# Graph kernel: sort keys kept by tile inside a chunk, and two ReLU outputs written in tile order

## The chip, the core and the metric

One core of a Trainium2 chip runs the whole program. The metric is device time of one execution in microseconds; the kernel before takes 4498.09 us (median of three runs, 4494.44 to 4501.6).

The engines are TensorE (PE, with its weight loads listed as PEld), VectorE (DVE), ScalarE (ACT), GpSimd (POOL) and SyncE (SP). Each works through its own list of instructions in order and waits for semaphores that the others raise.

## The reference

Four graph layers run one after the other over 100000 nodes with 64 features and 25000 edges (`src`, `dst`; sorted by `dst`). Each normalises its input by row, applies ReLU and adds its result to its input (pre-norm residual). What they compute, in short:

```
layer 0:  q = relu(agg(h) @ W3.T + b3) @ W4.T;  out = agg(q) + b4      # agg: degree-normalised sum over edges and self loop
layer 1:  out = expm(-t L) h                                           # 4 substeps x 20 Taylor terms over the edges
layer 2:  out = relu([sum, max, mean of the edge attributes, u] @ W1 + b1) @ W2 + b2
layer 3:  out = max over edges of relu([x_i, x_j - x_i] @ W.T + b)
```

The edges arrive ordered by `dst`. Layers 1 and 2 also need them grouped by `src`, so the kernel sorts them: each edge's place is the number of edges with a smaller `src`, plus the number of earlier edges with the same `src`.

## The kernel before

25000 edges are 50 chunks of 500. A chunk is 125 partitions x 4 edges: edge `4 p + u` of a chunk lies in partition p, tile u (`P` = 125, `U` = 4, `CE` = 500). A "tile" u is thus every fourth edge of the chunk. Where a chunk lies along the free axis, in edge order, `lane(a, u)` picks tile u as every fourth word, and `by_lane` views a row of words so that it can be walked tile by tile.

The setup stage (lines 263 to 548) loads weights and indices, builds histograms of `src` and `dst` over 125 x 800 counters, and writes tables to DRAM. Its longest list is POOL's: 200 indirect gathers of `x` rows (line 360). Near its end PE transposes `hi` (the high digit of `src`, `src // 800`) at line 421, DVE copies the result (line 548), and SP stores it as `hi_rows`, in edge order (line 326).

The first chunk loop (lines 872 to 1079) does two things at once for every chunk. It computes layer 0's first half: POOL gathers `x[dst]` and two sets of `node_words` (12 indirect gathers of 125 rows each per chunk, lines 884 to 891, through the helper at line 704), DVE normalises them, PE multiplies by W3 and W4, ACT applies ReLU. And it sorts, with the helper class `Sort`:

- `load`: SP broadcasts the chunk's `src` (from the input, int32, edge order) and `hi` over 125 partitions.
- `keys`: DVE makes `hiT`, the one-hot of `hi` by partition, 125 x 500.
- `one_hot(i)`, for each of the four tiles: DVE makes two one-hots (lines 783, 784), then compares each edge's key with those of tiles 0 to i of its chunk, times a mask `earlier`, and sums (line 787): 125, 250, 375 and 500 elements for i = 0 to 3.
- `select(i)` and `add`: PE multiplies `hiT` of tile i, as weights, by the running table `place` (line 821), and adds the chunk's one-hots to that table.
- `position(i)`: DVE picks the place (line 799).

In this loop `ZL` is the ReLU of the edges' own part of layer 0 (line 1011): ACT reads 128 x 500 words of a PSUM bank in edge order and writes them in edge order; PE then takes tile u of it as weights, every fourth word (line 1067). ACT's list has, ahead of this ReLU, copies of indices for the gathers three chunks on (line 987), which wait until the words of the next chunk are gathered.

`Z` in layer 2's loop (lines 1929 to 2060) is the same pattern: ReLU at line 2028, weights by `lane` at line 2057. PE's next transposes there wait for `l_attr`, which ACT loads, and ACT's own next step copies `l_ixe` behind the landing of the scatter of two chunks before (line 2031).

The order on every engine is written out by hand in `turn` functions; `pipeline` unrolls them in pairs of chunks. Nothing plans or reorders them.

## Time and profile before

| | us |
|---|---|
| median of three runs | 4498.09 |
| the profiled execution | 4499.09 |
| its span, first to last instruction | 4497.4 |
| PE busy | 2786.3 (62%) |
| DVE busy | 2978.1 (66%) |
| ACT busy | 982.4 (22%) |
| POOL busy | 3258.0 (72%) |

The span goes through stages: setup up to 360 us, the first chunk loop up to some 1360 us, second half of layer 0 up to about 1870 us, then the Taylor terms with the node work beside them, layer 2's loop from 3290 to 3670 us, and layer 3 to the end. Busy shares over the whole span mix these. A stage's limit is read from its own waits: an engine that is idle only for "issue" in a stage waits for nobody there.

In a row of the timeline the first number is the start in us from the span's start, the second the length in us; "[0.30 <-issue]" is the engine's idle time ahead of it and what ended it. A group shows total busy us and mean ns of one instruction.

### The profile page before, as it was taken

How to read it: one execution, taken by the hardware profiler on the slowest of the kernel's cores; microseconds unless marked ns; L12 is line 12 of the kernel's file. 1: busy time of each engine (PE TensorE's matmuls, PEld its weight loads, DVE VectorE, ACT ScalarE, POOL GpSimd, SP SyncE). 2: the span in 40 equal slices, each digit the busy share in tenths (PEclk: the TensorE clock that was granted, in tenths of full speed). 3: DMA queues.
4: the chain of work that ended last, by engine and by line, in shares of the span. 5: the costliest groups of instructions: out<-in, count | busy, mean ns of one | idle time of the engine just before them, and what ended most of it. 6: DMA issues, size and time to landing. Idle time of an engine off the chain costs nothing. (4 is left out here: it accounts for less than half of the span.)

```text
span 4497.4 us, 51000 instructions
## 1 busy us (share of the span) xinstructions
PE 2786.3 (62%) x9756; PEld 1828.6 (41%) x9756; DVE 2978.1 (66%) x6823; ACT 982.4 (22%) x2625; POOL 3258.0 (72%) x2545
## 2 busy tenths in 40 slices
PE   5734888888886576772888885321467740355554
PEld 3313555555554454552555554321344420122222
DVE  8974877777787999995899996221366640244443
ACT  0001222222222333331444442000001100122222
POOL 5777888888876777772888885777146668778877
PEclk9976878878885655555555555555555555555555
DMA  8212222222224555555444442111034432211111
GB/s 218 46 36 42 60 61 62 58 58 61 62 57 116 134 132 133 134 134 79 107 114 114 114 114 63 16 14 14 3 85 114 114 76 18 34 41 41 42 42 32
DMA packets 549660, 336.85 MB, mean 75 GB/s; under 512 B 374171, under 2 KB 490924, under 8 KB 549367
## 3 DMA queue, kind: packets, MB, share of 16 engines
q1 hardware_dynamic: 301735, 230.68, 18.3%
q0 software_dynamic: 141504, 63.14, 10.3%
q10 hardware_dynamic: 106382, 42.64, 4.1%
q14 instruction: 31, 0.25, 0.0%
q8 instruction: 8, 0.13, 0.0%
HBM read 188.78 MB, written 152.51 MB: 76 GB/s over the span
## 5 line engine op out<-in xcount | busy, mean ns | idle before, releaser
L717 POOL DMA_INDIRECT out_rows<-l_o,l_ixe x400 | 485.1, 1213 | 228.8 <-issue 228.8
L821 PE MATMUL banks<-place,sort_hiT 125*125 125x400 f32 x800 | 437.8, 683 | 29.9 <-DVE sort_hiT L773 29.2
L2275 PE MATMUL banks<-ident,l_h 125*64 125x125 f32 x400 | 92.4, 412 | 451.4 <-DVE l_h L221 451.4
L696 PEld LDWEIGHTS banks<-w_sb,n_z 128*125 128x125 f32 x1600 | 309.5, 299 | 134.9 <-issue 118.9
L710 POOL DMA_INDIRECT c_g<-qs_dst_by_edge,c_ixj x200 | 274.1, 1370 | 116.1 <-issue 107.5
L704 POOL DMA_INDIRECT t_g<-h_by_edge,t_ix x200 | 251.1, 1256 | 126.1 <-ACT t_ix L1481 75.8
L696 PE MATMUL banks<-w_sb,n_z 128*125 128x64 f32 x1600 | 327.2, 389 | 0.0
L360 POOL DMA_INDIRECT xq<-in_x,src_i x200 | 251.0, 1255 | 99.4 <-issue 99.4
L704 POOL DMA_INDIRECT c_words<-node_words,c_ixd x200 | 268.2, 1341 | 61.0 <-issue 61.0
L1111 POOL DMA_INDIRECT sorted_edges<-rec,c_ixp x200 | 260.4, 1302 | 69.1 <-issue 60.0
L704 POOL DMA_INDIRECT c_x<-in_x,c_ixd x200 | 260.3, 1301 | 65.3 <-issue 60.7
L704 POOL DMA_INDIRECT c_words<-node_words,c_ixs x200 | 262.1, 1310 | 61.0 <-issue 58.8
L717 POOL DMA_INDIRECT list<-lrec,t_list_at x200 | 252.5, 1262 | 61.0 <-issue 61.0
L704 POOL DMA_INDIRECT l_g<-x_by_run,l_ixs x200 | 244.2, 1221 | 65.3 <-issue 64.7
L2275 PEld LDWEIGHTS banks<-ident,l_h 125*64 125x64 f32 x400 | 62.0, 167 | 540.0 <-issue 530.4
L821 PEld LDWEIGHTS banks<-place,sort_hiT 125*125 125x125 f32 x800 | 232.8, 315 | 118.1 <-issue 106.4
L799 DVE CUSTOM_DVE_ANT_1 sort_products<-sort_lo,banks,sort_occ 125x800 f32<-125x800 f16 x200 | 207.6, 1038 | 42.4 <-issue 17.6
L234 PE MATMUL banks<-ident,n_h 125*128 125x125 f32 x400 | 106.6, 421 | 200.2 <-DVE n_h L221 200.2
L406 PE MATMUL banks<-lo_hot,hi_hot 125*125 125x400 f16 x792 | 177.5, 347 | 78.4 <-DVE lo_hot L507 72.3
L2186 DVE TENSOR_REDUCE l_sum<-l_g 125x8 f32<-125x512 f32 x50 | 34.3, 685 | 288.8 <-DMA l_g<-x_by_run,l_ixs 288.8
L241 PE MATMUL banks<-n_hT,w_sb 64*128 64x250 f32 x800 | 201.9, 655 | 37.9 <-ACT n_hT L666 37.7
L254 PE MATMUL banks<-ident,c_s 64*125 64x64 f32 x400 | 112.8, 419 | 153.2 <-DVE c_s L1171 77.1
(382 smaller groups left out, 7416.6 us busy)
## 6 DMA issues: line engine op xcount, KB each, us to landing
n_x<-in_x SPq DMA_DIRECT2D x100, 224.0 KB
n_xb<-in_x SPq DMA_DIRECT2D x100, 224.0 KB
out_rows<-n_o SPq DMA_DIRECT2D x100, 224.0 KB
terms<-zeros ACTq DMA_DIRECT2D x3, 5943.4 KB
sort_src<-in_src_pad SPq DMA_DIRECT2D x50, 244.1 KB
sort_hi<-hi_by_edge SPq DMA_DIRECT2D x50, 244.1 KB
out_rows<-l_o,l_ixe POOLq DMA_INDIRECT x400, 2.8
terms<-t_tr SPq DMA_DIRECT2D x50, 127.0 KB
```

Source lines behind the costliest of these rows:

```text
L241: ins = pe.matmul(ps[0:HID, odd, 0:CE // 2], w3_sb[odd * C:(odd + 1) * C, :], HT[odd * C:(odd + 1) * C, :], start=True, stop=True)
L254: ins = pe.transpose(ps[0:P, u * f:(u + 1) * f], lane(S[0:f, :], u), ident[0:f, 0:f])
L360: pool.indirect_dma_start(out=XQ[:, t, :], out_offset=None, in_=x, in_offset=bass.IndirectOffsetOnAxis(ap=src_i[:, t:t + 1], axis=0)).then ...
L406: ins = pe.matmul(hist[2 * k + a][0:P, 0:HALF], hi_hot[k][b][:, :], lo_hot[k][b][:, a * HALF:(a + 1) * HALF], start=False, stop=False, ski ...
L696: ins = pe.matmul(bank[7][0:P, (h * U + u) * C:(h * U + u + 1) * C], self.Z[h][:, tile_at(u)], w4_sb[:, :], start=False, stop=h * U + u == ...
L704: pool.indirect_dma_start(out=rows_sb[:, u * f:(u + 1) * f], out_offset=None, in_=table, in_offset=bass.IndirectOffsetOnAxis(ap=ix[:, u:u ...
L710: pool.indirect_dma_start(out=rows_sb[:, u * f:(u + 1) * f], out_offset=None, in_=table, in_offset=bass.IndirectOffsetOnAxis(ap=ix[:, u:u ...
L717: pool.indirect_dma_start(out=table, out_offset=bass.IndirectOffsetOnAxis(ap=ix[:, u:u + 1], axis=0), in_=rows_sb[:, u * f:(u + 1) * f], i ...
L799: dve.tensor_tensor_reduce(out=self.ttj[:, :, :], in0=self.lo_hot[i][:, :].rearrange("p (a c) -> p a c", a=2), in1=self.sel[0:P, :, 0:HALF ...
L821: ins = pe.matmul(self.sel[0:P, a, 0:HALF], lane(self.hiT[b][:, :], i), place[:, a * HALF:(a + 1) * HALF], start=True, stop=True)
L1111: pool.indirect_dma_start(out=pay, out_offset=bass.IndirectOffsetOnAxis(ap=ixp[b][:, u:u + 1], axis=0), in_=rec[b][:, u * PAYW:(u + 1) * P ...
L2275: ins = pe.transpose(lane(bank[4 * a + i][0:C, 0:CE], u), rU(H[a])[:, i * U + u, :], ident[0:P, 0:P])
```

## The change

`src` is no longer taken from the input for the sort. PE also transposes its f32 form `key[0]` at the end of the setup stage, into bank 6; DVE copies it into `by_row[0]`; SP stores it as `src_rows`. Both transposes now write each tile as 125 consecutive words, so `hi_rows` and `src_rows` hold a chunk tile by tile. `Sort.src_b` becomes f32, and `one_hot` and `select` read consecutive words where they read every fourth.

The two ReLUs now read the PSUM bank in steps of four words (tile by tile) and write consecutive words, so that the weight loads behind them read consecutive words. The products that fill those PSUM banks are as before.

```
--- before.py
+++ after.py
@@ -93,6 +93,7 @@
     delta_src = nc.dram_tensor("delta_by_place", [E + P, C], f32).ap()
     x3 = nc.dram_tensor("x3_by_run", [2 * E + 2 * U2 * P, C], f32).ap()
     hi_rows = nc.dram_tensor("hi_by_edge", [E], f32).ap()
+    src_rows = nc.dram_tensor("src_by_tile", [E], f32).ap()
     node_words = nc.dram_tensor("node_words", [N, NW], f32).ap()
     pay = nc.dram_tensor("sorted_edges", [E, PAYW], f32).ap()
     same_dst, same_src = (nc.dram_tensor(n, [E], u8).ap() for n in ("same_dst", "same_src"))
@@ -324,7 +325,8 @@
                     sp.dma_start(node_words.rearrange("(p c) o -> p c o", p=P), words[:, :, :]).then_inc(stored, 16)
                     sp.wait_ge(hi_r, 1)
                     sp.dma_start(tile_rows(hi_rows), hi_row[:, :]).then_inc(stored, 16)
-                    sp.wait_ge(stored, 64)
+                    sp.dma_start(tile_rows(src_rows), by_row[0][:, :]).then_inc(stored, 16)
+                    sp.wait_ge(stored, 80)
 
                 NLOAD = 16 * 21
 
@@ -418,7 +420,8 @@
                             ins.then_inc(hot_used[b], 1)
                     ins.then_inc(hist_done, 1)
                     for u in range(U):
-                        ins = pe.transpose(lane(bank[7][0:CHUNKS, 0:CE], u), by_lane(hi[0][:, :])[:, u, :], ident[0:P, 0:P])
+                        pe.transpose(bank[7][0:CHUNKS, u * P:(u + 1) * P], by_lane(hi[0][:, :])[:, u, :], ident[0:P, 0:P])
+                        ins = pe.transpose(bank[6][0:CHUNKS, u * P:(u + 1) * P], by_lane(key[0][:, :])[:, u, :], ident[0:P, 0:P])
                     ins.then_inc(hi_T, 1)
 
                     pe.wait_ge(offs_in, 1)
@@ -545,7 +548,8 @@
                     link(dve.scalar_tensor_tensor(out=dend_n, in0=cnt[:, :], scalar=0.0, in1=dend_n, op0=ALU.is_gt, op1=ALU.mult))
                     dve.tensor_scalar(dend_n, dend_n, float(E), None, ALU.add).then_inc(tabs_ready, 1)
                     dve.wait_ge(hi_T, 1)
-                    dve.tensor_copy(hi_row[:, :], bank[7][0:CHUNKS, 0:CE]).then_inc(hi_r, 1)
+                    dve.tensor_copy(hi_row[:, :], bank[7][0:CHUNKS, 0:CE])
+                    dve.tensor_copy(by_row[0][:, :], bank[6][0:CHUNKS, 0:CE]).then_inc(hi_r, 1)
 
 
 
@@ -744,7 +748,7 @@
 
             def __init__(self, alloc):
                 sb, sem, sems = alloc
-                self.src_b, self.hi_b, self.hiT = ([sb(f"sort_{n}{b}", [P, CE], dt) for b in range(2)] for n, dt in (("src", i32), ("hi", f32), ("hiT", f32)))
+                self.src_b, self.hi_b, self.hiT = ([sb(f"sort_{n}{b}", [P, CE], dt) for b in range(2)] for n, dt in (("src", f32), ("hi", f32), ("hiT", f32)))
                 self.lo_hot, self.hi_hot = [sb(f"sort_lo{i}", [P, ND], f16) for i in range(U)], [sb(f"sort_hi_hot{i}", [P, P], f16) for i in range(U)]
                 self.khl_c, self.occ, self.pos_c = sb("sort_khl", [P, U, 3]), sb("sort_occ", [P, U]), sb("sort_pos", [P, U])
                 self.eq, self.ttj = sb("sort_eq", [P, CE]), sb("sort_products", [P, 2, HALF])
@@ -761,7 +765,7 @@
                 if exists(CHUNKS, m, k - 2):
                     sp.wait_ge(self.hot_r, (c - 1) * U)
                     sp.wait_ge(self.hiT_r, c - 1)
-                sp.dma_start(self.src_b[b][:, :], src_pad[bass.ds(c * CE + 1, CE)].partition_broadcast(P)).then_inc(self.keys_in[b], 16)
+                sp.dma_start(self.src_b[b][:, :], src_rows[bass.ds(c * CE, CE)].partition_broadcast(P)).then_inc(self.keys_in[b], 16)
                 sp.dma_start(self.hi_b[b][:, :], hi_rows[bass.ds(c * CE, CE)].partition_broadcast(P)).then_inc(self.keys_in[b], 16)
 
             def keys(self, dve, m, k):
@@ -784,8 +788,8 @@
                 dve.tensor_scalar(self.lo_hot[i][:, :], iota_lo[:, :], self.khl_c[:, i, 2:3], None, ALU.is_equal)
                 if i > 0 or exists(CHUNKS, m, k - 1):
                     dve.wait_ge(self.hot_r, c * U + i)
-                dve.scalar_tensor_tensor(out=r3(self.eq)[:, 0:i + 1, :], in0=by_lane(self.src_b[b][:, :])[:, 0:i + 1, :], scalar=self.khl_c[:, i, 0:1],
-                                         in1=r3(earlier)[:, U - 1 - i:, :], op0=ALU.is_equal, op1=ALU.mult, accum_out=self.occ[:, i:i + 1]).then_inc(self.hot_r, 1)
+                dve.scalar_tensor_tensor(out=self.eq[:, 0:(i + 1) * P], in0=self.src_b[b][:, 0:(i + 1) * P], scalar=self.khl_c[:, i, 0:1],
+                                         in1=earlier[:, (U - 1 - i) * P:], op0=ALU.is_equal, op1=ALU.mult, accum_out=self.occ[:, i:i + 1]).then_inc(self.hot_r, 1)
 
             def position(self, dve, m, k, i):
 
@@ -818,7 +822,7 @@
                 if i > 0 or exists(CHUNKS, m, k - 1):
                     pe.wait_ge(self.pos_r, c * U + i)
                 for a in range(2):
-                    ins = pe.matmul(self.sel[0:P, a, 0:HALF], lane(self.hiT[b][:, :], i), place[:, a * HALF:(a + 1) * HALF],
+                    ins = pe.matmul(self.sel[0:P, a, 0:HALF], self.hiT[b][:, i * P:(i + 1) * P], place[:, a * HALF:(a + 1) * HALF],
                                     start=True, stop=True)
                 ins.then_inc(self.sel_done, 1)
 
@@ -1008,7 +1012,7 @@
                         indices(m, k + 3)
                         if now:
                             act.wait_ge(zl_mm, c + 1)
-                            act.activation(ZL[b][:, :], bank[6][0:HID, 0:CE], ACT.Relu, bias=b3_sb[:, :]).then_inc(zl_r, 1)
+                            act.activation(r3(ZL[b]), bank[6][0:HID, 0:CE].rearrange("h (p u) -> h u p", u=U), ACT.Relu, bias=b3_sb[:, :]).then_inc(zl_r, 1)
                             act.wait_ge(aT_mm, c + 1)
                             act.activation(AT[b][:, :], bank[0][0:2 * C, 0:CE // 2], ACT.Copy).then_inc(aT_r, 1)
                             act.wait_ge(ql_mm, c + 1)
@@ -1064,7 +1068,7 @@
                         if exists(CHUNKS, m, k - 1):
                             pe.wait_ge(ql_r, c)
                         for u in range(U):
-                            ins = pe.matmul(bank[7][0:P, u * C:(u + 1) * C], lane(ZL[b][:, :], u), w4_sb[:, :], start=True, stop=True)
+                            ins = pe.matmul(bank[7][0:P, u * C:(u + 1) * C], ZL[b][:, u * P:(u + 1) * P], w4_sb[:, :], start=True, stop=True)
                         ins.then_inc(ql_mm, 1)
                         pe.wait_ge(aT_r, c + 1)
                         w3_products(pe, two[0], AT[b], z_mm)
@@ -2025,7 +2029,7 @@
                         act.wait_ge(z_mm[b], q + 1)
                         if exists(CHUNKS, m, k - 2):
                             act.wait_ge(l2_mm[b], q)
-                        act.activation(Z[b][:, :], bank[4 * b + 1][0:HID, 0:CE], ACT.Relu, bias=b1u[:, :]).then_inc(z_r[b], 1)
+                        act.activation(r3(Z[b]), bank[4 * b + 1][0:HID, 0:CE].rearrange("h (p u) -> h u p", u=U), ACT.Relu, bias=b1u[:, :]).then_inc(z_r[b], 1)
                         if exists(CHUNKS, m, k - 2):
                             act.wait_ge(sent[b], q * (16 * U))
                         act.activation(ixe[b][:, :], srcS_end[:, bass.ds(c * U, U)], ACT.Copy).then_inc(ixe_r[b], 1)
@@ -2054,7 +2058,7 @@
                             if exists(CHUNKS, m, k - 2):
                                 pe.wait_ge(o_r[b], q)
                             for u in range(U):
-                                ins = pe.matmul(bank[4 * b + 2][0:P, u * C:(u + 1) * C], lane(Z[b][:, :], u), w2_sb[:, :], start=True, stop=True)
+                                ins = pe.matmul(bank[4 * b + 2][0:P, u * C:(u + 1) * C], Z[b][:, u * P:(u + 1) * P], w2_sb[:, :], start=True, stop=True)
                             ins.then_inc(l2_mm[b], 1)
 
                     pipeline(pe, turn, CHUNKS, 1, 0)
```

## Rows read from the trace of the kernel before

**Rows 1.** Busy time by engine, 361.9 to 1335.5 us; (x) instructions; then clock, DMA.
```profile
361.90:1335.50 973.60, 815.75 (x2719) 540.53 (x2717) 753.44 (x1853) 264.21 (x730) 790.59 (x600) 0.80 0.27 59
```

**Rows 2.** POOL's gathers of the first loop, grouped: busy, mean ns, idle, its releasers.
```profile
L704 POOL DMA_INDIRECT c_words<-node_words,c_ixd x200 | 268.2, 1341 | 61.0 <-issue 61.0
L704 POOL DMA_INDIRECT c_words<-node_words,c_ixs x200 | 262.1, 1310 | 61.0 <-issue 58.8 <-DMA x_dst_by_edge<-c_x 1.5 <-DVE c_xc L208 0.6
L704 POOL DMA_INDIRECT c_x<-in_x,c_ixd x200 | 260.3, 1301 | 65.3 <-issue 60.7 <-ACT c_ixd L988 4.7
```

**Rows 3.** POOL in time, ahead of the loop: start, length, what, idle before.
```profile
374.00 1.21 POOL L704 DMA_INDIRECT c_words<-node_words,c_ixs  x1 [0.30 <-issue]
```

**Rows 4.** Comparisons and gathers of one chunk, then two more gathers of the kind.
```profile
709.51 0.64 DVE L787 SCALAR_TENSOR_TENSOR sort_eq<-sort_src,sort_khl,earlier 125x250 f32<-125x250 int32 x1
709.70 1.50 POOL L704 DMA_INDIRECT c_x<-in_x,c_ixd  x1 [0.30 <-issue]
...
711.31 0.87 DVE L787 SCALAR_TENSOR_TENSOR sort_eq<-sort_src,sort_khl,earlier 125x375 f32<-125x375 int32 x1
711.50 1.72 POOL L704 DMA_INDIRECT c_x<-in_x,c_ixd  x1 [0.30 <-issue]
...
716.37 1.10 DVE L787 SCALAR_TENSOR_TENSOR sort_eq<-sort_src,sort_khl,earlier 125x500 f32<-125x500 int32 x1
716.55 1.95 POOL L704 DMA_INDIRECT c_words<-node_words,c_ixd  x1 [0.30 <-issue]
...
405.19 1.96 POOL L704 DMA_INDIRECT c_words<-node_words,c_ixd  x1 [0.30 <-issue]
...
1303.27 1.92 POOL L704 DMA_INDIRECT c_words<-node_words,c_ixd  x1 [0.30 <-issue]
```

**Rows 5.** DVE instructions by shape, and line 518 in time.
```profile
L787 DVE SCALAR_TENSOR_TENSOR sort_eq<-sort_src,sort_khl,earlier 125x500 f32<-125x500 int32 x50 | 55.3, 1106 | 0.0
L787 DVE SCALAR_TENSOR_TENSOR sort_eq<-sort_src,sort_khl,earlier 125x375 f32<-125x375 int32 x50 | 44.1, 881 | 0.0
L787 DVE SCALAR_TENSOR_TENSOR sort_eq<-sort_src,sort_khl,earlier 125x250 f32<-125x250 int32 x50 | 33.0, 661 | 0.0
L787 DVE SCALAR_TENSOR_TENSOR sort_eq<-sort_src,sort_khl,earlier 125x125 f32<-125x125 int32 x50 | 21.4, 428 | 0.0
L208 DVE SCALAR_TENSOR_TENSOR c_xc<-c_sum,c_x 125x512 f32<-125x512 f32 x50 | 34.6, 692 | 1.7
L949 DVE TENSOR_TENSOR c_a<-c_a,dinv_d 125x256 f32<-125x256 f32 x50 | 21.3, 425 | 6.3
...
283.63 1.57 DVE L518 TENSOR_TENSOR place<-words,cnt 125x800 f32<-125x800 f32 x1
```

**Rows 6.** POOL's last gather, the last two scans, one chunk's strided and consecutive products.
```profile
1334.11 1.32 POOL L704 DMA_INDIRECT c_words<-node_words,c_ixs  x1 [0.30 <-issue]
...
1324.88 1.25 DVE L934 TENSOR_TENSOR_SCAN c_s<-mask_d,c_s,banks 64x500 f32<-64x500 uint8 x1 [1.44 <-PE banks L227]
...
1342.10 1.25 DVE L934 TENSOR_TENSOR_SCAN c_s<-mask_d,c_s,banks 64x500 f32<-64x500 uint8 x1 [1.48 <-PE banks L227]
...
1351.05 1.82 PE L1067 MATMUL banks<-w_sb,c_z_own 128*125 128x64 f32 x8
...
1354.98 0.99 PE L1074 MATMUL banks<-w_sb,c_z 128*125 128x64 f32 x8
```

**Rows 7.** Waits of two loops (total, times, longest) and ReLU l_z in time.
```profile
ACT c_ixs L987 <- DMA c_words<-node_words,c_ixs: 203.7, 47, 10.9
...
3486.51 0.68 ACT L2028 ACTIVATE l_z<-banks,b1u 128x500 f32<-128x500 f32 x1 [5.24 <-PE banks L2052]
...
ACT l_ixe L2031 <- DMA out_rows<-l_o,l_ixe: 84.0, 45, 4.0
PE banks L2046 <- DMA l_attr<-sorted_edges: 55.0, 43, 4.1
```

**Rows 8.** POOL's last gather of the setup stage.
```profile
356.32 1.21 POOL L360 DMA_INDIRECT xq<-in_x,src_i  x1 [0.30 <-issue]
```

More of the change, by code:

```diff
@@ L95, in gnn @@
     hi_rows = nc.dram_tensor("hi_by_edge", [E], f32).ap()
+    src_rows = nc.dram_tensor("src_by_tile", [E], f32).ap()
     node_words = nc.dram_tensor("node_words", [N, NW], f32).ap()
@@ L326, in _ @@
                     sp.dma_start(tile_rows(hi_rows), hi_row[:, :]).then_inc(stored, 16)
-                    sp.wait_ge(stored, 64)
+                    sp.dma_start(tile_rows(src_rows), by_row[0][:, :]).then_inc(stored, 16)
+                    sp.wait_ge(stored, 80)
                 NLOAD = 16 * 21
@@ L420, in _ @@
                     for u in range(U):
-                        ins = pe.transpose(lane(bank[7][0:CHUNKS, 0:CE], u), by_lane(hi[0][:, :])[:, u, :], ident[0:P, 0:P])
+                        pe.transpose(bank[7][0:CHUNKS, u * P:(u + 1) * P], by_lane(hi[0][:, :])[:, u, :], ident[0:P, 0:P])
+                        ins = pe.transpose(bank[6][0:CHUNKS, u * P:(u + 1) * P], by_lane(key[0][:, :])[:, u, :], ident[0:P, 0:P])
                     ins.then_inc(hi_T, 1)
@@ L547, in _ @@
                     dve.wait_ge(hi_T, 1)
-                    dve.tensor_copy(hi_row[:, :], bank[7][0:CHUNKS, 0:CE]).then_inc(hi_r, 1)
+                    dve.tensor_copy(hi_row[:, :], bank[7][0:CHUNKS, 0:CE])
+                    dve.tensor_copy(by_row[0][:, :], bank[6][0:CHUNKS, 0:CE]).then_inc(hi_r, 1)
         class Nodes:
@@ L746, in __init__ @@
                 sb, sem, sems = alloc
-                self.src_b, self.hi_b, self.hiT = ([sb(f"sort_{n}{b}", [P, CE], dt) for b in range(2)] for n, dt in (("src", i32), ("hi", f32), ("hiT", f32)))
+                self.src_b, self.hi_b, self.hiT = ([sb(f"sort_{n}{b}", [P, CE], dt) for b in range(2)] for n, dt in (("src", f32), ("hi", f32), ("hiT", f32)))
                 self.lo_hot, self.hi_hot = [sb(f"sort_lo{i}", [P, ND], f16) for i in range(U)], [sb(f"sort_hi_hot{i}", [P, P], f16) for i in range(U)]
@@ L786, in one_hot @@
                     dve.wait_ge(self.hot_r, c * U + i)
-                dve.scalar_tensor_tensor(out=r3(self.eq)[:, 0:i + 1, :], in0=by_lane(self.src_b[b][:, :])[:, 0:i + 1, :], scalar=self.khl_c[:, i, 0:1],
-                                         in1=r3(earlier)[:, U - 1 - i:, :], op0=ALU.is_equal, op1=ALU.mult, accum_out=self.occ[:, i:i + 1]).then_inc(self.hot_r, 1)
+                dve.scalar_tensor_tensor(out=self.eq[:, 0:(i + 1) * P], in0=self.src_b[b][:, 0:(i + 1) * P], scalar=self.khl_c[:, i, 0:1],
+                                         in1=earlier[:, (U - 1 - i) * P:], op0=ALU.is_equal, op1=ALU.mult, accum_out=self.occ[:, i:i + 1]).then_inc(self.hot_r, 1)
             def position(self, dve, m, k, i):
@@ L820, in select @@
                 for a in range(2):
-                    ins = pe.matmul(self.sel[0:P, a, 0:HALF], lane(self.hiT[b][:, :], i), place[:, a * HALF:(a + 1) * HALF],
+                    ins = pe.matmul(self.sel[0:P, a, 0:HALF], self.hiT[b][:, i * P:(i + 1) * P], place[:, a * HALF:(a + 1) * HALF],
                                     start=True, stop=True)
@@ L1010, in turn @@
                             act.wait_ge(zl_mm, c + 1)
-                            act.activation(ZL[b][:, :], bank[6][0:HID, 0:CE], ACT.Relu, bias=b3_sb[:, :]).then_inc(zl_r, 1)
+                            act.activation(r3(ZL[b]), bank[6][0:HID, 0:CE].rearrange("h (p u) -> h u p", u=U), ACT.Relu, bias=b3_sb[:, :]).then_inc(zl_r, 1)
                             act.wait_ge(aT_mm, c + 1)
@@ L1066, in turn @@
                         for u in range(U):
-                            ins = pe.matmul(bank[7][0:P, u * C:(u + 1) * C], lane(ZL[b][:, :], u), w4_sb[:, :], start=True, stop=True)
+                            ins = pe.matmul(bank[7][0:P, u * C:(u + 1) * C], ZL[b][:, u * P:(u + 1) * P], w4_sb[:, :], start=True, stop=True)
                         ins.then_inc(ql_mm, 1)
@@ L2027, in turn @@
                             act.wait_ge(l2_mm[b], q)
-                        act.activation(Z[b][:, :], bank[4 * b + 1][0:HID, 0:CE], ACT.Relu, bias=b1u[:, :]).then_inc(z_r[b], 1)
+                        act.activation(r3(Z[b]), bank[4 * b + 1][0:HID, 0:CE].rearrange("h (p u) -> h u p", u=U), ACT.Relu, bias=b1u[:, :]).then_inc(z_r[b], 1)
                         if exists(CHUNKS, m, k - 2):
@@ L2056, in turn @@
                             for u in range(U):
-                                ins = pe.matmul(bank[4 * b + 2][0:P, u * C:(u + 1) * C], lane(Z[b][:, :], u), w2_sb[:, :], start=True, stop=True)
+                                ins = pe.matmul(bank[4 * b + 2][0:P, u * C:(u + 1) * C], Z[b][:, u * P:(u + 1) * P], w2_sb[:, :], start=True, stop=True)
                             ins.then_inc(l2_mm[b], 1)
```

2 lines of the change are left out of this document (1 added, 1 removed).

## The prediction

> **What bounds the kernel now.** I read the times by stage first, to see which part of the span the change touches at all. The Sort helper and the own-edge network run only in the first chunk loop, from 361.9 us to about 1359 us, 50 chunks of 500 edges. The other ReLU, `l_z`, runs in the loop from 3290 to 3670 us.
>
> In the first loop I then asked each engine what it waits for. PE is busy 84% of it and DVE 77% [rows 1], which invites the conclusion that matmuls or comparisons bound it. The grouped rows of POOL say otherwise: 600 gathers, and the 187.3 us of idle time before them are almost wholly "issue", 0.30 us ahead of each, with 1.5 + 0.6 + 4.7 us for anything else [rows 2]. The reader should see an engine that never waits for another: POOL's gathers are issued back to back, so the loop lasts as long as they do. The busy time in [rows 1] plus about 0.305 us x 599 of issue is 790.6 + 182.7 = 973.3 us, the stretch itself (973.6 us).
>
> A gather that runs beside nothing takes 1.21 us [rows 3]. 600 of them would take 726 us; they take 790.6, so some 64 us (1.3 us per chunk) are stretch. Only that part can shrink.
>
> What stretches them is in the timeline of one chunk [rows 4]. A gather that starts 0.18 us after a `sort_eq` comparison has begun does not take 1.21 us but 1.95 us beside the 500-wide comparison, 1.72 us beside the 375-wide, 1.50 us beside the 250-wide. In each pair the stretch (0.74, 0.51, 0.29 us) is the time the comparison still had to run, less 0.16 to 0.18 us. So POOL is held until the comparison ends. There are 27 such gathers beside the 500-wide form (first and last shown), 10 beside the 375-wide and 10 beside the 250-wide; beside the 125-wide the stretch is 0.06 us, which I leave at nothing.
>
> *The rule of the notes here.* The Trainium skill (SBUF — State Buffer, "Who interferes with whom") says that a VectorE instruction with two SBUF inputs holds the port it shares with GpSimd, against GpSimd instructions that read SBUF, and for its whole length; the pairs in [rows 4] agree. The same section infers that such an instruction does not hold up descriptor generation; by that half POOL would gain nothing from a shorter comparison and the time would stay near 4498 us. The 1.95 us against 1.21 us speak against that half.
>
> **The change part by part.**
>
> *Comparisons.* 200 instructions stay 200; their first input is read at consecutive words, in f32, instead of at every fourth word, in int32. Before: 1106, 881, 661 and 428 ns for 500, 375, 250 and 125 elements [rows 5], about 1.81 ns per element. Is it the step or the int32? `place<-words,cnt` at line 518 reads one f32 input at every fourth word: 1.57 us for 800, while two-input f32 instructions over consecutive words take 692 ns for 512 and 425 ns for 256 [rows 5], 1.043 ns per element, which would be 992 ns for 800. The step alone makes 1.6 of it, so I take the consecutive f32 price: 679, 549 and 419 ns, which is 427, 332 and 242 ns less. If the accumulating form kept its old length the saving would be nothing; that is the lower bound. (The Trainium skill, Advanced Engine Details and Errata, "Memory Cachelines", puts the loss at one word per 16-byte line. The rows agree.)
>
> DVE's own saving, (427 + 332 + 242 + about 140) = 1.1 us per chunk, is off the bound and by itself worth nothing: DVE would wait longer. What counts is POOL's: 27 x 0.427 + 10 x 0.332 + 10 x 0.242 = 11.5 + 3.3 + 2.4 = 17.3 us. This supposes that the comparisons meet the gathers as often as now. The other 36 us or so of stretch (64 less these 47 gathers' 27 x 0.74 + 10 x 0.51 + 10 x 0.29 = 28) must have other causes. The candidates are the one-hot instructions at lines 783 and 784 in front of each comparison, and the two-input instructions at 949, 961, 974 and 208. These stay as they are. Bounds for the term: 0, and 64 us if all stretch went.
>
> *Weight loads of `sort_hiT` and `c_z_own`.* In the last chunk eight passes of line 1067 (strided) take 1.82 us, eight of line 1074 (consecutive, the same shape) 0.99 us [rows 6]: 0.83 us per chunk on PE. POOL hides all of it while it gathers. It shows only behind the last gather, which ends at 1335.43 us [rows 6].  The last two chunks, with the gathers running out, start their scans 17.2 us apart [rows 6] against 973.6/50 = 19.5 us on the mean; this is about what the ring PE - ACT - DVE can do without POOL, and it says that nothing becomes the bound when POOL gains 0.35 us per chunk. In those two chunks the ring saves the weight loads (0.83) and the 500-wide comparison (0.43) each: 2 x 1.26 = 2.5 us. Bounds: 0 to 2.5 us. For the loads of line 821, which have longer matmuls beside them, I take nothing.
>
> *ReLU reading PSUM at every fourth word.* No row shows ScalarE reading PSUM in steps. Bounds: nothing, and the factor of the strided DVE read, 1.6 to 1.8, taken on the 0.68 us of `l_z` [rows 7]: up to +0.55 us each. In the first loop this lies in the ring's slack (17.2 against 19.5 us; besides, ScalarE sits 203.7 us there, 4.3 us a time, waiting for POOL's words just ahead of this ReLU [rows 7]). In the `l_z` loop ScalarE waits 1.9 us for the scatter's landing behind the ReLU (84.0 us over 45 times) and PE 1.3 us for `l_attr` (55.0 over 43) behind the products of line 2057 [rows 7]. So +0.55 us is covered twice over; I take 0 and keep +0.5 us x 50 = +25 us as what an uncovered ReLU would cost.
>
> *Weight loads of `l_z`.* Covered by the same waits: 0.
>
> *Setup.* Four more transposes on PE, one more copy of 50 x 500 on DVE, one more store on SP, one more wait. All lie near 280 to 317 us; POOL's own gathers of this stage run until 357.5 us [rows 8], so 40 us cover them: 0.
>
> Sum: -17.3 - 2.5 = -19.8 us, say -20. The profiled execution took 4499.1 us (span 4497.4 and 1.7 around it), 1.0 us above the median of the runs. 4499.1 - 20 = 4479; against the median 4478.
>
> **The rivals.**
>
> *More of the stretch goes.* How often a gather starts inside a DVE instruction depends on how the two sequences slide past each other, and the change alters the ring's lengths. If the 500-wide comparison (27 of 50 chunks, 0.74 us each) mostly stops meeting a gather, stretch falls to 15 to 30 us: 4447 to 4465 us. For: 27 of 50 is more than chance would give a 0.6 us instruction in a 1.5 us cycle. Against: the meeting seems to bring itself about, since the comparison starts just behind a gather's end.
>
> *The stretch changes its owner.* A shorter comparison lets the one-hot instructions or the two-input ones hold POOL instead, or POOL was held by something else than the comparison all along: stretch stays near 55 to 63 us, and only the last chunks gain: 4490 to 4498 us. For: over half of the stretch is not the comparisons' even now. Against: the exact lengths of the pairs in [rows 4].
>
> *Slower: the stepped PSUM read.* If ScalarE's ReLU over steps of four words took not 0.68 but 3.5 us, the loop of `l_z` would lose (3.5 - 0.68 - 1.6, the middle of the two waits) = 1.2 us per chunk, 61 us, and the first loop's gain of 20 us would not make it up: 4499 + 61 - 20 = 4540 us. It begins to count at about 2.3 us per ReLU in that loop (slack used up), and from 2.7 us the whole kernel is slower. The Trainium skill (the same "Memory Cachelines" section) gives PSUM lines of 8 bytes and says that any non-consecutive pattern slows matmuls significantly; of ScalarE it says nothing and no run here shows it. Against: it needs four times the present length, where the strided DVE rows show under twice.
>
> **How the numbers follow.** Forecast 4465 to 4489: 0.48. More stretch gone: 0.20. Owner changes, within 9 us of the median: 0.22. Slower by the PSUM read, or a worse meeting pattern: 0.10. What this measurement can tell from no change is about 0.2%, 9 us, so 4489 to 4507 counts as the same. Faster: 0.48 + 0.20 = 0.68; same 0.22; slower 0.10. The likeliest case gives 4478; its own range is 4465 to 4489. The range for 8 in 10 takes in most of the two neighbours: 4450 to 4499.
>
> **What would show it.** In the trace after: the comparisons near 680, 550, 420 and 290 ns; gathers still with 0.30 us of "issue" and nothing else before them; their mean in the loop down from 1318 ns (790.6 us over 600) towards 1289 ns; the loop some 20 us shorter and every later stage of the same length; line 1067 at about 1.0 us for eight; the ReLUs under 1.2 us. Wrong if the comparisons keep their length, if POOL begins to wait for `c_ixd` or `c_h` (the ring has become the bound), or if the `l_z` loop takes over 380 us.

## The result and the profile after

The changed kernel took 4460.23 us (median of 4 runs, 4459.13 to 4461.81), the kernel before 4496.92 us on the same chip (4 runs, 4494.44 to 4501.6): a ratio of 0.9916, 95% interval 0.9903 to 0.9928, or 37 us faster. The forecast was 4478 us. The wide range (4450 to 4499) holds the time, the likeliest case's own range (4465 to 4489) misses it by 5 us, and the rival "More of the stretch goes" (4447 to 4465) is the one that came.

The profiled execution took 4461.81 us with a span of 4460.1, against 4499.09 and 4497.4 before, so 37.3 us of span went. Line numbers are up by 4 in the loop (708 is the gather, 791 the comparison). First, the same stretch as [rows 1], from the first gather of the first loop to the end of the last, in the same columns (span of the stretch; busy PE, weight loads, DVE, ACT, POOL; granted clock; DMA):

```profile
364.60:1298.50 933.90, 742.33 (x2721) 435.05 (x2719) 701.93 (x1853) 264.12 (x730) 751.22 (x600) 0.84 0.28 62
```

The stretch is 933.9 us instead of 973.6: 39.7 us less, more than the whole gain. POOL's busy time fell by 39.4 us of these with the same 600 gathers. The rest is small: the first gather starts 2.7 us later (361.91 to 364.59), the way from the last gather's end to the next stage's first gather is 1.6 us shorter (31.3 to 29.7), and everything behind it takes 3132.0 us instead of 3130.7.

POOL's groups in this loop, answering to [rows 2] (busy, mean ns, then idle time and what ended it):

```profile
L708 POOL DMA_INDIRECT c_words<-node_words,c_ixd x200 | 251.0, 1255 | 61.0 <-issue 61.0
L708 POOL DMA_INDIRECT c_words<-node_words,c_ixs x200 | 250.5, 1252 | 61.0 <-issue 55.2 <-DMA x_dst_by_edge<-c_x 4.0 <-DVE c_xc L209 1.8
L708 POOL DMA_INDIRECT c_x<-in_x,c_ixd x200 | 249.8, 1249 | 65.0 <-issue 60.7 <-ACT c_ixd L992 4.4
```

The idle columns have hardly moved: POOL still issues back to back and waits for nobody, so it is still the bound. All of the gain stands in the means: 1341, 1310 and 1301 ns became 1255, 1252 and 1249. With 1.213 us taken for a quiet gather the stretch (what the gathers take beyond that) was 790.6 - 600 x 1.213 = 62.8 us and is now 751.2 - 727.8 = 23.4 us. [rows 3] shows 1.21 us, and the loop's gathers under 1.225 us have a mean of 1.209 to 1.210 us in every run, so each stretch below is some 2 us too small; their differences hold.

DVE's instructions by shape in the first loop, answering to [rows 5]:

```profile
L791 DVE SCALAR_TENSOR_TENSOR sort_eq<-sort_src,sort_khl,earlier 125x500 f32<-125x500 f32 x50 | 36.6, 731 | 0.0
L209 DVE SCALAR_TENSOR_TENSOR c_xc<-c_sum,c_x 125x512 f32<-125x512 f32 x50 | 34.8, 697 | 1.7
L791 DVE SCALAR_TENSOR_TENSOR sort_eq<-sort_src,sort_khl,earlier 125x375 f32<-125x375 f32 x50 | 30.1, 602 | 0.0
L791 DVE SCALAR_TENSOR_TENSOR sort_eq<-sort_src,sort_khl,earlier 125x250 f32<-125x250 f32 x50 | 23.7, 473 | 0.0
L953 DVE TENSOR_TENSOR c_a<-c_a,dinv_d 125x256 f32<-125x256 f32 x50 | 21.3, 425 | 6.3
L791 DVE SCALAR_TENSOR_TENSOR sort_eq<-sort_src,sort_khl,earlier 125x125 f32<-125x125 f32 x50 | 17.0, 340 | 0.0
```

The 500, 375, 250 and 125 wide comparisons are shorter by 375, 279, 188 and 88 ns; `c_xc` and `c_a`, which the change does not touch, are as long as before. One chunk's 500-wide comparison with the gather that starts inside it, answering to the pairs in [rows 4] (start, length):

```profile
836.51 0.72 DVE L791 SCALAR_TENSOR_TENSOR sort_eq<-sort_src,sort_khl,earlier 125x500 f32<-125x500 f32 x1
836.69 1.62 POOL L708 DMA_INDIRECT c_x<-in_x,c_ixd  x1 [0.30 <-issue]
```

The stretch of this pair is 0.41 us where it was 0.74: the comparison had 0.54 us to run when the gather started. But such pairs have also become rare. For each stretched gather of the loop I looked up the DVE instruction that was running when it started, and summed the stretch over 1.213 us by that instruction (count, us):

| DVE instruction at the gather's start | before | after |
|---|---|---|
| comparison, 500 wide | 27, 19.5 | 7, 2.9 |
| comparison, 375, 250 and 125 wide | 29, 8.6 | 20, 4.3 |
| one-hot `sort_lo` (line 784, now 788) | 77, 12.4 | 38, 5.5 |
| `c_xc` | 26, 7.5 | 2, 0.8 |
| `c_a` | 34, 7.2 | 19, 1.6 |
| `c_h` | 12, 4.7 | 32, 7.7 |
| `c_x` | 17, 3.0 | 4, 0.7 |

The comparisons' stretch fell by 20.9 us; the other rows fell by 18.5 us net, though their code is the same. So nearly half of the gain, and part of what the comparisons show too, is that DVE's instructions stretch fewer gathers. That is the question for the runs. Below, a "holder" is an instruction that stretches gathers, and a "meeting" is a gather that it stretched, as counted in the table.

A gather that starts inside a holder need not be stretched: it depends on how far into the instruction it starts. Take the instructions with two SBUF inputs (the comparisons from 250 wide up, `c_xc`, `c_h`, `c_x`, the second `c_a` and the instruction added in e5) in the thirteen traces, and the gathers that started in them at least 0.2 us before their end. Of 333 gathers that started in the first 0.04 us, 332 were not stretched; of 1128 that started 0.08 us or more in, all were. After the change, 13 of the 23 gathers that start in the 375-wide comparison are of the first kind, like this one:

```profile
888.28 0.61 DVE L791 SCALAR_TENSOR_TENSOR sort_eq<-sort_src,sort_khl,earlier 125x375 f32<-125x375 f32 x1
888.30 1.21 POOL L708 DMA_INDIRECT c_x<-in_x,c_ixd  x1 [0.30 <-issue]
```

In `sort_lo`, 100 gathers start after the change and 81 before, but 33 against 3 of them in its first 0.08 us. So fewer meetings means in part that gathers start at other moments of the same instructions, and not that fewer start in them.

### The profile page after: what moved, and what is told of

Its sections match the earlier page's. It is cut to its first block and busy times, and to the rows that moved or that the text cites. A ratio compares the mean times of both kernels' runs of the same rounds, so it can differ in the third digit from the quotient of the medians.

```text
span 4460.1 us, 50964 instructions
## 1 busy us (share of the span) xinstructions
PE 2704.4 (61%) x9760; PEld 1709.4 (38%) x9760; DVE 2923.2 (66%) x6824; ACT 983.2 (22%) x2625; POOL 3219.3 (72%) x2545
## 5 line engine op out<-in xcount | busy, mean ns | idle before, releaser
L825 PE MATMUL banks<-place,sort_hiT 125*125 125x400 f32 x800 | 408.6, 645 | 32.0 <-DVE sort_hiT L777 29.4
L700 PEld LDWEIGHTS banks<-w_sb,n_z 128*125 128x125 f32 x1600 | 320.8, 309 | 140.1 <-issue 129.4
L700 PE MATMUL banks<-w_sb,n_z 128*125 128x64 f32 x1600 | 338.8, 399 | 0.0
L362 POOL DMA_INDIRECT xq<-in_x,src_i x200 | 250.9, 1255 | 102.2 <-issue 102.2
L708 POOL DMA_INDIRECT c_x<-in_x,c_ixd x200 | 249.8, 1249 | 65.0 <-issue 60.7
L708 POOL DMA_INDIRECT c_words<-node_words,c_ixd x200 | 251.0, 1255 | 61.0 <-issue 61.0
L708 POOL DMA_INDIRECT c_words<-node_words,c_ixs x200 | 250.5, 1252 | 61.0 <-issue 55.2
L825 PEld LDWEIGHTS banks<-place,sort_hiT 125*125 125x125 f32 x800 | 169.0, 230 | 144.6 <-issue 97.8
L510 DVE TENSOR_SCALAR lo_hot<-iota_lo,lo 125x800 f16<-125x800 f16 x400 | 196.3, 491 | 0.0
```

The source lines that it names most:

```text
L362: pool.indirect_dma_start(out=XQ[:, t, :], out_offset=None, in_=x, in_offset=bass.IndirectOffsetOnAxis(ap=src_i[:, t:t + 1], axis=0)).then ...
L510: ins = dve.tensor_scalar(lo_hot[k][b][:, :], iota_lo[:, :], lo[k][:, bass.ds(t, 1)], None, ALU.is_equal)
L700: ins = pe.matmul(bank[7][0:P, (h * U + u) * C:(h * U + u + 1) * C], self.Z[h][:, tile_at(u)], w4_sb[:, :], start=False, stop=h * U + u == ...
L708: pool.indirect_dma_start(out=rows_sb[:, u * f:(u + 1) * f], out_offset=None, in_=table, in_offset=bass.IndirectOffsetOnAxis(ap=ix[:, u:u ...
L825: ins = pe.matmul(self.sel[0:P, a, 0:HALF], self.hiT[b][:, i * P:(i + 1) * P], place[:, a * HALF:(a + 1) * HALF], start=True, stop=True)
```

## The experiments

Each ratio below is against the kernel before, run beside it on the same chip. "Stretch" is POOL's time in the 600 gathers over 600 x 1.213 us, in the profiled execution. Two theories stood at first: **length** (gathers meet comparisons as before, and each meeting costs less), and **meeting** (the change alters DVE's sequence, so that the moments at which DVE instructions and gathers coincide are others).

**e1_compare_only**: the changed kernel with the weight loads and both ReLUs as before, so that only the comparisons are consecutive.

```
-    pe.transpose(bank[7][0:CHUNKS, u * P:(u + 1) * P], by_lane(hi[0][:, :])[:, u, :], ...)
+    pe.transpose(lane(bank[7][0:CHUNKS, 0:CE], u), by_lane(hi[0][:, :])[:, u, :], ...)
...
-    ins = pe.matmul(self.sel[0:P, a, 0:HALF], self.hiT[b][:, i * P:(i + 1) * P], ...)
+    ins = pe.matmul(self.sel[0:P, a, 0:HALF], lane(self.hiT[b][:, :], i), ...)
...
-    act.activation(r3(ZL[b]), bank[6][0:HID, 0:CE].rearrange("h (p u) -> h u p", u=U), ...)
+    act.activation(ZL[b][:, :], bank[6][0:HID, 0:CE], ...)
```

> Only the comparisons read consecutive words; weight loads and both ReLUs stay in edge order. Length theory (POOL's gathers are held until a comparison ends, so what counts is how long comparisons are): stretch of the 600 gathers near the changed kernel's (about 25 us against 64 before), time 4460 to 4470 us. Meeting theory (what counts is the PE ring's length, which decides whether comparisons and gathers meet): comparisons at 731 ns, but 20 or more meetings of the 500-wide form stay, stretch about 46 us (64 less 17.3), time near 4479 us.

Measured: 4468.66 us, ratio 0.9941 (0.9924 to 0.9957); 29 us faster. Its stretch is 30.1 us, and the 500-wide comparison meets a gather 30 times, as often as before (12.0 us, 0.40 each). That lies between the two expectations for the stretch, with the time in the range of the length theory and the meetings of the 500-wide comparison as the other theory had them. The change of the comparisons alone gives most of the gain. Yet `sort_lo` fell from 77 meetings to 23 and `c_xc` from 26 to 11, which length does not say.

**e2_weights_only**: the other half; `hi` by tile, both ReLUs in tile order, comparisons strided in int32 as before.

```
-    dve.scalar_tensor_tensor(out=self.eq[:, 0:(i + 1) * P], in0=self.src_b[b][:, 0:(i + 1) * P], ...
+    dve.scalar_tensor_tensor(out=r3(self.eq)[:, 0:i + 1, :], in0=by_lane(self.src_b[b][:, :])[:, 0:i + 1, :], ...
```

> Only the weight loads (hi by tile, both ReLUs in tile order) are consecutive; the comparisons stay at every fourth word in int32. Length theory: comparisons at 1106 ns, stretch stays 55 to 70 us, time 4493 to 4499 us (at most 2 us from the last chunks). Meeting theory: the ring is 0.8 us shorter per chunk, meetings move, stretch falls by 15 us or more, time below 4483 us.

Measured: 4482.51 us (7 runs), ratio 0.9967 (0.9956 to 0.9979): 15 us faster. Its comparisons are as long as before, and its gathers are quicker all the same (stretch 51.3 us):

```profile
L704 POOL DMA_INDIRECT c_x<-in_x,c_ixd x200 | 264.7, 1324 | 65.1 <-issue 60.8 <-ACT c_ixd L988 4.3
L704 POOL DMA_INDIRECT c_words<-node_words,c_ixd x200 | 254.2, 1271 | 61.0 <-issue 61.0
...
L787 DVE SCALAR_TENSOR_TENSOR sort_eq<-sort_src,sort_khl,earlier 125x500 f32<-125x500 int32 x49 | 54.1, 1104 | 0.0
```

`c_words<-c_ixd` fell from 1341 to 1271 ns while `c_x<-in_x` rose from 1301 to 1324: the same hold falls on other gathers. Length alone falls with this run, though the stretch fell by 11.5 us and not by the 15 that the meeting theory asked for. Only the weight loads and the order of the ReLUs' output differ, so the moments must have moved through them; on which path, the run does not show.

**e3_edge_order_relu**: the changed kernel with both ReLUs and their products back in edge order; comparisons and `hi` by tile stay.

```
-    act.activation(r3(Z[b]), bank[4 * b + 1][0:HID, 0:CE].rearrange("h (p u) -> h u p", u=U), ...)
+    act.activation(Z[b][:, :], bank[4 * b + 1][0:HID, 0:CE], ...)
...
-    ins = pe.matmul(..., Z[b][:, u * P:(u + 1) * P], w2_sb[:, :], ...)
+    ins = pe.matmul(..., lane(Z[b][:, :], u), w2_sb[:, :], ...)
```

> The changed kernel with the two ReLUs and the products behind them back in edge order (strided weight loads of c_z_own and l_z). Length theory: the same as the changed kernel within 9 us (4455 to 4469 us), the l_z loop unchanged. Meeting theory: stretch rises by 10 us or more as the ring is 0.8 us longer again, time 4470 us or more.

Measured: 4467.87 us, ratio 0.9941 (0.9924 to 0.9957); the medians put it 7.6 us above the changed kernel. This does not decide between the theories as they were set down: the time lies within the range given for length (4455 to 4469), and the stretch rose by 7 us, not by 10. The difference lies in the first loop (stretch 30.4 us), not in the loop of `l_z`. The 375-wide and 250-wide comparisons now meet a gather in 43 chunks of 50 each (12.1 and 6.1 us), and `c_h` in 3: another pattern again, with the comparisons as short as after.

**e4_int32_keys**: the changed kernel with the keys by tile kept in int32.

```
-    src_rows = nc.dram_tensor("src_by_tile", [E], f32).ap()
+    src_rows = nc.dram_tensor("src_by_tile", [E], i32).ap()
...
-    sp.dma_start(tile_rows(src_rows), by_row[0][:, :])
+    sp.dma_start(tile_rows(src_rows), src_row[:, :])
```

> The changed kernel with the keys by tile kept as int32 words. If the step of four words made the comparisons long: 500-wide at 731 ns as with f32, time 4460 us within 9. If the conversion from int32 made them long: 500-wide near 1100 ns, stretch 45 us or more, time 4480 us or more.

Measured: 4462.16 us, ratio 0.9924 (0.9907 to 0.9941). Its 500-wide comparison:

```profile
L791 DVE SCALAR_TENSOR_TENSOR sort_eq<-sort_src,sort_khl,earlier 125x500 f32<-125x500 int32 x50 | 36.4, 729 | 0.0
```

729 ns with int32 words, 731 with f32: the step made the comparisons long, the type did not.

**e5_two_inputs** and **e6_one_input**: what kind of DVE instruction holds a gather? Both put one more instruction, whose output nothing reads, ahead of the 500-wide comparison of the changed kernel. The first reads SBUF twice, the second once; they take 671 and about 660 ns.

```
+    if i == U - 1:   # e5
+        dve.tensor_tensor(out=self.extra[:, :], in0=earlier[:, :], in1=earlier[:, :], op=ALU.add)
...
+    if i == U - 1:   # e6
+        dve.tensor_reduce(out=self.extra[:, 0:1], in_=earlier[:, :], axis=AX.X, op=ALU.add)
```

> The changed kernel with one more DVE instruction per chunk, ahead of the 500-wide comparison: a sum of two SBUF inputs of 500 words (about 680 ns), whose result nobody reads. Theory (a gather that starts while a DVE instruction with two SBUF inputs runs is held to its end): gathers are stretched by this instruction itself, in 10 or more chunks by up to 0.5 us, 4 to 15 us of stretch carried by it. Rival (gathers are held only by what is long because of its stepped reads or by chance of position): none is stretched by it. Time in either case 4460 to 4480 us, as the ring has 1 us of slack per chunk.

> The same place and nearly the same length (about 680 ns), but a reduction of one SBUF input of 500 words into one word. Theory: no gather is stretched by this instruction, however often one starts during it; the stretch by the others moves by up to 10 us either way, since the ring is 0.7 us longer and meetings shift. Rival (any DVE work at that moment holds POOL): as much stretch by it as in the run with two inputs.

Measured: 4460.85 us, ratio 0.9918 (0.9902 to 0.9933), and 4460.11 us, 0.9919 (0.9904 to 0.9935). Neither time differs from the changed kernel's, but the traces tell the two kinds apart. Of e5, the added instruction and the gather that started in it:

```profile
1133.28 0.66 DVE L793 TENSOR_TENSOR sort_extra<-earlier 125x500 f32<-125x500 f32 x1
...
1133.46 1.56 POOL L708 DMA_INDIRECT c_x<-in_x,c_ixd  x1 [0.30 <-issue]
```

And of e6:

```profile
721.16 0.65 DVE L793 TENSOR_REDUCE sort_extra<-earlier 125x1 f32<-125x500 f32 x1
721.34 1.21 POOL L708 DMA_INDIRECT c_x<-in_x,c_ixd  x1 [0.30 <-issue]
```

Both gathers started 0.18 us into the added instruction; the one beside the reduction took its 1.21 us. Counting gathers that started with at least 0.2 us of the added instruction left: e5 had 3, all stretched; e6 had 30, none stretched, and 29 of these started at least 0.13 us into it. Three are few (10 or more were expected), but `c_h`, which also reads SBUF twice, adds 31 of 32 in the changed kernel; the one exception started 0.02 us into it. In e5 the added instruction met so few gathers that its holding cost 1.0 us in all.

**e7_rstd_in_psum**: the changed kernel with one of `c_h`'s two inputs moved from SBUF to a free corner of a PSUM bank. Nothing else.

```
-    s_, v_, sd_, rs_ = (... for n in ("sum", "var", "std", "rstd"))
+    s_, v_, sd_ = (... for n in ("sum", "var", "std"))
+    rs_ = [bank[6][0:P, CE:CE + E8]] * 2
```

> The changed kernel with the eight reciprocal deviations per chunk kept in spare columns of bank 6 instead of SBUF, so that c_h (32 gathers, 7.7 us of stretch in the changed kernel) has one SBUF input and one PSUM input. Theory: no gather is stretched by c_h; total stretch 14 to 20 us instead of 23, time 4450 to 4458 us, a little faster than the changed kernel. Rival (length alone counts, whatever the inputs): c_h goes on stretching gathers, time as the changed kernel, 4460 us.

Measured: 4460.45 us (5 runs), ratio 0.9915 (0.9902 to 0.9929): no gain. First `c_h` in the changed kernel, then in e7:

```profile
858.57 0.69 DVE L978 SCALAR_TENSOR_TENSOR c_h<-c_xc,c_rstd 125x512 f32<-125x512 f32 x1
858.65 1.69 POOL L708 DMA_INDIRECT c_words<-node_words,c_ixd  x1 [0.30 <-issue]
```

```profile
987.24 0.69 DVE L979 SCALAR_TENSOR_TENSOR c_h<-c_xc,banks 125x512 f32<-125x512 f32 x1
987.36 1.21 POOL L708 DMA_INDIRECT c_words<-node_words,c_ixd  x1 [0.30 <-issue]
```

The same instruction with the same 0.69 us held its gather for 0.48 us there and for nothing here (23 such gathers, none stretched). So `c_h`'s 7.7 us went. But the gathers that now start earlier meet others: `c_xc` 0.8 to 6.4 us, `c_a` 1.6 to 4.8, the 500-wide comparison 2.9 to 8.0. The stretch is 26.2 us, not the 14 to 20 expected. For `c_h` the mechanism is shown, and with it why freeing this one holder bought nothing.

**e8_before_one_input**, **e9_before_second** and **e10_before_short**: can the moments alone move the time? They take the kernel before, strided int32 comparisons and all, and add a one-input reduction that holds no gather, so that DVE does strictly more work: 500 words ahead of the 500-wide comparison, 500 words ahead of the 250-wide, and 125 words ahead of the 500-wide.

```
+    if i == U - 1:   # e8
+        dve.tensor_reduce(out=self.extra[:, 0:1], in_=earlier[:, :], axis=AX.X, op=ALU.add)
...
+    if i == 1:       # e9
+        dve.tensor_reduce(out=self.extra[:, 0:1], in_=earlier[:, 0:500], axis=AX.X, op=ALU.add)
...
+    if i == U - 1:   # e10
+        dve.tensor_reduce(out=self.extra[:, 0:1], in_=earlier[:, 0:125], axis=AX.X, op=ALU.add)
```

> The kernel before with the same reduction of one SBUF input ahead of the 500-wide comparison: nothing that holds POOL gets shorter or longer, only the moments move. Meeting theory: stretch moves by 5 us or more either way from 63 us, with the lengths of the comparisons unchanged (time 4480 to 4510 us). Length theory: stretch stays 58 to 68 us and the time within 5 us of 4497.

> The kernel before with a reduction of one SBUF input of 500 words ahead of the 250-wide comparison: the long comparisons stay, only the moments move, otherwise than in the run with the reduction ahead of the 500-wide one. Length-and-meeting theory (long comparisons allow stretch anywhere from some 35 to 65 us by where they meet the gathers; short ones keep it at 23 to 30 us): stretch 35 to 65 us, time 4470 to 4500 us, never down to the 4460 us of the changed kernel. Meeting theory alone: a lucky position reaches 30 us or less, time 4465 us or less.

> The kernel before with a short reduction (125 words, about 0.29 us) ahead of the 500-wide comparison. Length-and-meeting theory: stretch 35 to 65 us, time 4470 to 4500 us. Meeting theory alone: 30 us or less is within reach, time 4465 us or less.

Measured: 4480.13 us, ratio 0.9962 (0.9946 to 0.9977); 4469.71 us, 0.9953 (0.9936 to 0.997); 4473.69 us (5 runs), 0.9961 (0.9947 to 0.9975). Useless work on DVE made the kernel 17, 23 and 19 us faster. In e8, the group of gathers that was slowest before, the added instruction, and the comparisons as long as ever:

```profile
L704 POOL DMA_INDIRECT c_words<-node_words,c_ixd x200 | 256.0, 1280 | 61.0 <-issue 61.0
...
L790 DVE SCALAR_TENSOR_TENSOR sort_eq<-sort_src,sort_khl,earlier 125x500 f32<-125x500 int32 x49 | 54.1, 1104 | 0.0
...
L789 DVE TENSOR_REDUCE sort_extra<-earlier 125x1 f32<-125x500 f32 x49 | 32.5, 663 | 0.0
```

The stretches are 39.0, 36.3 and, in e10's profiled execution, 24.9 us; that execution was the fastest of its five (4464.95, the others 4473 to 4476), and its stretch broke the expectation of the length-and-meeting theory while the median kept to the one for the time (e9's median misses it by 0.3 us). There the 500-wide comparison meets 20 gathers late in its run, for 2.4 us in all, where 27 cost 19.5 in the kernel before.

**e11_one_sbuf_input**: the version that the runs point to. If one holder makes way for the next, take several at once: the changed kernel with one input or the intermediate result of `c_xc`, `c_h`, `c_a` and `c_x` in PSUM, in places that are free at that time.

```
-    s_, v_, sd_, rs_ = (... for n in ("sum", "var", "std", "rstd"))
+    v_, sd_ = (... for n in ("var", "std"))
+    s_, rs_ = [bank[7][0:P, U * C:U * C + E8]] * 2, [bank[6][0:P, CE:CE + E8]] * 2
...
-    dve.tensor_tensor(out=r3(A[b]), in0=r8(H8[b])[:, U:E8, :], in1=prows(bank[1]), op=ALU.add)
+    dve.tensor_tensor(out=prows(bank[7]), in0=r8(H8[b])[:, U:E8, :], in1=prows(bank[1]), op=ALU.add)
...
-    dve.tensor_tensor(out=r3(A[b]), in0=r3(A[b]), in1=brd(dinv_d[:, bass.ds(c * U, U)], U), op=ALU.mult)
+    dve.tensor_tensor(out=r3(A[b]), in0=prows(bank[7]), in1=brd(dinv_d[:, bass.ds(c * U, U)], U), op=ALU.mult)
...
-    dve.tensor_tensor(out=r3(X1[b]), in0=XQ[:, bass.ds(c * U, U), :], in1=r3(QL[b]), op=ALU.add)
+    dve.tensor_tensor(out=r3(X1[b]), in0=XQ[:, bass.ds(c * U, U), :], in1=prows(bank[7]), op=ALU.add)
```

> The changed kernel with one input of c_xc, c_h, c_a and c_x taken from PSUM, so that of the DVE instructions in the loop only the comparisons have two SBUF inputs. Theory (only an instruction with two SBUF inputs, or one of the one-hot kind, holds POOL): none of the four stretches a gather; if meetings stay as they are, stretch 11 to 16 us and time 4448 to 4454 us; if, as in the run with c_h alone, others meet more gathers instead, stretch stays 20 to 27 us and the time 4455 to 4462 us. Rival (length alone): the four go on stretching gathers.

Measured: 4446.84 us, ratio 0.9898 (0.9882 to 0.9915), 46 us under the kernel before. POOL's groups:

```profile
L708 POOL DMA_INDIRECT c_x<-in_x,c_ixd x200 | 250.8, 1254 | 64.9 <-issue 60.7 <-ACT c_ixd L993 4.3
L708 POOL DMA_INDIRECT c_words<-node_words,c_ixs x200 | 247.8, 1239 | 61.0 <-issue 58.8 <-DMA x_dst_by_edge<-c_x 1.8 <-DVE c_xc L209 0.3
L708 POOL DMA_INDIRECT c_words<-node_words,c_ixd x200 | 246.3, 1231 | 61.0 <-issue 61.0
```

The stretch is 17.1 us, the lowest of all, and what is left lies with the comparisons (12.8) and the one-hots and `sort_hiT` (5.3). 41 gathers started inside `c_h` or `c_xc` and 19 inside `c_a` or `c_x`, each with at least 0.2 us of the instruction left, and none of them took over 1.26 us. By medians it beats both kernels. Its interval overlaps the changed kernel's (0.9903 to 0.9928), and the two were not run side by side, so its lead over the changed kernel is likely, not shown.

## Why the prediction was right or wrong

**The bound: right.** POOL's issue bounds the first loop before and after, and a gather that starts inside certain DVE instructions ends late. What the prediction read from three pairs, the runs show by taking the cause away: two SBUF inputs hold (31 of 32 beside `c_h`, 3 of 3 in e5); a reduction of one input, or an instruction with one of its two inputs in PSUM, does not (0 of 30 in e6, 0 of 23 in e7). What the prediction does not have is the moment: its three pairs all start some 0.18 us into the comparison, and those that start in the first 0.04 us are not held. Nor is the number of inputs the whole rule. The one-hots `sort_lo` (one f16 row) and `sort_hiT` (one f32 row) hold as well: of the gathers that started 0.08 us or more into them with 0.2 us left, 492 of 492 and 116 of 119 were stretched in the thirteen traces. No run here changed them, so what they have in common with the others stays open.

The Trainium skill (SBUF — State Buffer, "Who interferes with whom") says that a VectorE instruction with at most one SBUF input, outside the 2-port perf modes, does not contend with GpSimd, and that one with two contends with a GpSimd instruction that reads SBUF; the counts above for two inputs, for the reduction and for an input in PSUM agree. Its inference that descriptor generation is not held by two inputs does not fit this kernel's gathers: 1.69 us beside `c_h` from SBUF, 1.21 us with one input in PSUM. Whether `sort_lo` and `sort_hiT` ran in a 2-port mode no trace here shows.

**The comparisons' length: the right cause, a size off.** The step, not the type, is the cause (e4). The prediction took 679, 549, 419 and some 290 ns; measured are 731, 602, 473 and 340. The slope is as priced ((731 - 340) / 375 = 1.043 ns per element); what is missing is a fixed 50 ns. e5's plain two-input instruction over the same 500 words takes 671 ns, and `c_xc`, of the comparison's operation but without accumulating, 697 ns for 512, so the extra goes with the accumulating form. No row before showed that form over consecutive words.

**The failed step: "This supposes that the comparisons meet the gathers as often as now."** They do not. The term was 17.3 us by constant counts; the stretch fell by 39.4. The 500-wide comparison went from 27 meetings to 7, `sort_lo` from 77 to 38, `c_xc` from 26 to 2, and `c_h` rose from 12 to 32; of the 39.4 us, the holders whose code did not change gave 18.5. The prediction listed the holders of the other 36 us and wrote "These stay as they are". Their code did; their moments did not.

How much is length and how much is moments? With the old long comparisons, five kernels with different moments (before, e2, e8, e9, e10) have medians 0 to 23 us under the kernel before, and stretches of 62.8, 51.3, 39.0, 36.3 and 24.9 us. With the short ones, seven (the changed kernel, e1, and e3 to e7) have medians 29 to 37 us under it and stretches of 23.4 to 30.4 us. The kernel before has the longest stretch of all, so 15 to 23 us could be had by moving its moments without shortening anything; of the 37 us, 14 to 22 are then left for the shorter comparisons, about the predicted 17.3. This split is my reading of twelve kernels and is not shown; the two effects do not add, since a shorter holder also moves the moments. The bands also meet: e10's profiled execution, with the long comparisons, had 24.9 us of stretch and was 28 us under the kernel before, as far as e1's median with the short ones.

The prediction did name this in the rival, with a chance of 0.20, and argued against it that "the meeting seems to bring itself about". e1 bears that out for itself (30 meetings, the comparisons alone changed), e3 and the changed kernel do not (11 and 7). 27 of 50 was not a property of the kernel but of one pattern. So the time lies in the wide range because that range took in this neighbour: the sum said -20 us and -37 came, and that the sum's 17.3 lies near the 14 to 22 above does not confirm its counts.

**The last chunks.** Predicted -2.5 us, measured -1.6 from the last gather to the next stage. The products of `c_z_own` did become as quick as those of `c_z`, as the prediction said ("about 1.0 us for eight"; 1.82 in [rows 6]). PE in time, one of the last chunks:

```profile
1297.52 0.98 PE L1071 MATMUL banks<-w_sb,c_z_own 128*125 128x64 f32 x8
...
1300.50 0.98 PE L1078 MATMUL banks<-w_sb,c_z 128*125 128x64 f32 x8
```

**The ReLUs' stepped read of PSUM: right, nothing.** The two ReLUs after, `c_z_own` and `l_z` (duration min/median/max in ns):

```profile
L1015 ACT ACTIVATE c_z_own<-banks,b_sb x50: 657/659/678, 402.9 to 1311.9; 128x500 f32<-128x500 f32 x50
```

```profile
L2032 ACT ACTIVATE l_z<-banks,b1u x50: 677/677/677, 3256.7 to 3620.7; 128x500 f32<-128x500 f32 x50
```

Before, `l_z` took 0.68 us [rows 7] and `c_z_own` had the same median of 659 ns. The bound of +0.55 us each, and with it the rival "Slower: the stepped PSUM read", has no ground: the step of four words costs ScalarE nothing here.

**`l_z`'s weight loads: right, nothing.** The waits that were to cover them are still there, answering to [rows 7]:

```profile
PE banks L2050 <- DMA l_attr<-sorted_edges: 78.4, 42, 6.4
ACT l_ixe L2035 <- DMA out_rows<-l_o,l_ixe: 76.1, 45, 5.8
```

PE waits longer for `l_attr` (55.0 to 78.4 us), so what PE gained in this loop became wait: from the first `l_z` to the last it takes 364.7 us, as before (364.8).

**Setup: predicted 0.** The first gather came 2.7 us later, but e3, with the same setup, starts it at 361.79 us, as early as the kernel before (361.91). That is scatter between executions, as are the +1.3 us behind the first loop.

**What stays open** is why the moments fall as they do. ACT waits for POOL's words in 47 of 50 chunks (203.7 us before [rows 7], 221.2 after), so the ring of DVE and PE is timed by POOL, and POOL's gathers by the ring's holds. Which pattern such a loop settles into I could not work out from the profile, nor for any of the eleven runs.

## What to carry to other kernels

Where one engine issues back to back and another stretches some of its instructions, count two things apart: how long a holder holds, and how often it is met at a moment at which it holds; the second changes with any edit to the loop, even one that adds useless work. Forecast such a term with a range over patterns rather than with the present counts, above all when the present pattern holds a long instruction in over half of the turns. What lowered the stretch most here was to change the kind of several holders at once (e11, one input in PSUM); freeing a single one passed its share to others (e7).

## What was not expected of the hardware

- One more DVE instruction of 0.27 to 0.66 us per chunk, needed by nobody, made the kernel 17 to 23 us faster (e8 to e10).
- A gather that starts in a DVE instruction of 0.69 us is 0.48 us late when both inputs lie in SBUF, and not late at all when one of them, of 8 words per partition, lies in PSUM (e7).
- A gather that starts in the first 0.04 us of an instruction with two SBUF inputs is not late (332 of 333 in the thirteen traces); `c_h` itself then took 736 ns on the mean (15 cases) instead of 692.
- The accumulating comparison takes 731 ns for 500 consecutive words, a plain two-input addition 671 ns (e5).
- Weight loads from every fourth word, 128 x 125 in f32, had a median of 325 ns in e3's `c_z_own` and before in `l_z`; consecutive ones in `l_z` after range from 183 to 336 ns with a median of 331, at a mean granted clock of 0.59 in that loop. In the median, consecutive words gained the loads of `l_z` nothing; those of `c_z_own`, in the first loop at a mean granted clock of 0.84, fell from 325 to 189 ns.
